# A clear of a scrap tile on GpSimd after each gather in the edge loop of a graph attention layer

**Profiler page.** How to read it: one execution, slowest core, us unless ns; L and a number is a source line. 1 busy time by engine, 2 the same in 40 slices (tenths; PEclk the granted TensorE clock), 3 DMA queues, 4 the chain that set the end, 5 groups by cost and what they waited for, 6 DMA issues and landing times.

```text
span 1349.9 us, 14396 instructions
## 1 busy us (share of the span) xinstructions
PE 1016.4 (75%) x4937; PEld 988.5 (73%) x4937; DVE 565.4 (42%) x1504; ACT 385.1 (29%) x827; POOL 750.2 (56%) x790
## 2 busy tenths in 40 slices
PE   4552778777787777877787778777877787778895
PEld 3352778777787777877787778767877787778895
DVE  4012434444344443443434443534444344444654
ACT  1331222222222223222322132331423232324244
POOL 6265666665666655656565556655655565566100
PEclk9675555555555555555555555555555555555555
DMA  8562544544545435445445335434544543544410
GB/s 199 159 166 62 129 104 124 127 114 126 129 116 140 112 98 137 106 98 130 105 104 141 93 99 132 112 94 112 133 100 98 141 104 93 137 108 104 99 43 15
DMA packets 93767, 153.29 MB, mean 114 GB/s; under 512 B 53005, under 2 KB 71631, under 8 KB 88980
## 3 DMA queue, kind: packets, MB, share of 16 engines
q1 hardware_dynamic: 49856, 73.72, 22.9%
q0 software_dynamic: 37008, 75.28, 21.4%
q10 hardware_dynamic: 6822, 3.31, 1.0%
HBM read 142.26 MB, written 9.98 MB: 113 GB/s over the span
## 4 chain that ended last, share of the span: by engine, by line
PE 48%; another core or an unknown queue 29%; DVE 19%; issue 2%; ACT 1%; DMA 1%; DVEq 0%; SPq 0%
PE ps_q L921 16%; PE ps_e L910 15%; PE ps_seg L931 14%; DVE kq L687 4%; DVE ps_last L701 3%; DVE node_stage L715 3%; DVE kqe L694 3%; DVE node_stage L676 2%; DVE acc_t L730 2%; PE ps_q L858 1%; DMA w_all<-biases_in 1%; PE ps_e L858 1%; PE ps_seg L858 1%; PE ps_last L858 0%
## 5 line engine op out<-in xcount | busy, mean ns | idle before, releaser
L449 POOL DMA_INDIRECT kv<-kv_table,src_idx x750 | 718.5, 958 | 497.6 <-DVE node_stage L715 259.1
L931 PE MATMUL ps_seg<-node_stage 128*104 128x80 f32 x1564 | 312.9, 382 | 243.7 <-DVE node_stage L715 243.7
L931 PEld LDWEIGHTS ps_seg<-node_stage 128*104 128x104 f32 x1564 | 291.8, 291 | 259.1 <-DVE node_stage L715 259.1
L910 PE MATMUL ps_e<-w_all,ea 97*128 97x96 f32 x1564 | 379.3, 424 | 37.0 <-DVE kqe L694 25.8
L910 PEld LDWEIGHTS ps_e<-w_all,ea 97*128 97x128 f32 x1564 | 357.0, 333 | 37.5 <-DVE kqe L694 26.1
L921 PE MATMUL ps_q<-q_win,pick_t 80*128 80x96 f32 x1564 | 376.4, 421 | 5.8 <-issue 5.7
L687 DVE TENSOR_TENSOR kq<-kv,ps_q 128x384 f32<-128x384 f32 x196 | 107.7, 550 | 633.2 <-remote 328.3
L921 PEld LDWEIGHTS ps_q<-q_win,pick_t 80*128 80x128 f32 x1564 | 357.8, 333 | 6.2 <-issue 5.9
L542 ACT ACTIVATE node_stage<-clipped 128x32 f32<-128x32 f32 x196 | 44.9, 229 | 878.7 <-DVE clipped L708 743.0
L533 ACT ACTIVATE distance<-rel_bc,neg_part 80x512 bf16<-80x512 bf16 x196 | 138.3, 705 | 2.6 <-issue 2.5
L536 ACT ACTIVATE pick_t<-distance 80x512 f32<-80x512 bf16 x196 | 123.2, 629 | 6.4
(11 more groups left out here) (66 smaller groups left out, 230.7 us busy)
## 6 DMA issues: line engine op xcount, KB each, us to landing
ea<-ea_t_in SPq DMA_DIRECT2D x49, 768.0 KB
rel_bc<-rel_rows_dram SPq DMA_DIRECT2D x49, 320.0 KB
kv<-kv_table,src_idx POOLq DMA_INDIRECT x750
q_win<-q_table SPq DMA_DIRECT2D x196, 30.0 KB
kv_table<-node_stage SPq DMA_DIRECT2D x5, 960.0 KB, 4.8
x_both<-x_t_in SPq DMA_DIRECT2D x5, 480.0 KB, 8.5
q_table<-node_stage SPq DMA_DIRECT2D x5, 480.0 KB, 6.1
x_both<-x_rows_in ACTq DMA_DIRECT2D x10, 240.0 KB
```

The source lines that it names most:

```text
L449: pool.indirect_dma_start(rows[0:n, :], None, table, bass.IndirectOffsetOnAxis(ap=src_idx[0:n, tile:tile + 1], axis=0)).then_inc(semaphore ...
L910: last = nc.tensor.matmul(ps_e[group % 2][:, t * DIM:(t + 1) * DIM], ea[:, quad % EA_RING, at:at + P], w_e, start=True, stop=True)
L931: last = nc.tensor.matmul(ps_seg[group % 2][0:SUMS, 0:WINDOW], msg[:, group % MSG_RING, t, :], pick[:, group % PICK_RING, t, :], start=(t ...
```

**Timings so far.**

| what | value |
|---|---|
| device time, median of 3 runs | 1352.78 us (1348.68 to 1353.33) |
| profiled execution, its own time | 1351.76 us |
| its span, first to last instruction | 1349.9 us |
| mean granted TensorE clock | 0.520 |
| busy: PE / DVE / ACT / POOL | 1016.4 / 565.4 / 385.1 / 750.2 us |
| gathers of the loop (L449, from `kv_table`) | 750, 958 ns each |
| idle of DVE before `kq` (L687), released by "remote" / by `ps_q` | 328.3 / 296.4 us |
| idle of POOL before a gather, released by DVE's message (L715) | 259.1 us, 60 times |
| longest chain, by engine | PE 48%, another core or an unknown queue 29%, DVE 19% |

**Reference program.**

```python
Q, K, V = x @ Wq + bq, x @ Wk + bk, x @ Wv + bv          # per node, as (N, 8, 12)
E = (edge_attr @ We + be).reshape(-1, 8, 12)              # per edge
score = K[src] * Q[dst] / sqrt(12) * E
score = exp(clip(score.sum(-1, keepdims=True), -5.0, 5.0))
msg = V[src] * score
wV = segment_sum(msg, dst, num_segments=N)
Z = segment_sum(score, dst, num_segments=N)
out = layernorm(x + (wV / (Z + 1e-6)).reshape(N, 96))     # no scale, no shift
```

**Patch.** Behind every gather of the loop GpSimd writes zeros into a tile of 128x128 f32 that nothing reads. Each of these writes waits for the one before it. The gathers of the first 8 groups have none behind them.

```diff
+        spacer = sb("spacer", [P, P], F32)
...
+        e_space = sem("e_space")
...
+            def space(number):
+                if number:
+                    pool.wait_ge(e_space, number)
+                nc.gpsimd.memset(spacer[:], 0.0).then_inc(e_space, 1)
+
             def windowed(streamed):
                 for group in range(EARLY, GROUPS):
                     slot = group % KV_RING
...
                     for t in range(tiles_of(group)):
                         gather(kv[:, slot, t, :], kv_table, group, t, e_kv[slot])
+                        space((group - EARLY) * GROUP_TILES + t)
```

**Predicted.** Waits that follow GpSimd's runs of gathers were taken to bound the loop; with clears, GpSimd itself. 74 us before the loop, 750 x 1.52 = 1140 us of gathers and 30 us at the end gave 1244 us, range 1175 to 1410 us.

**Effect.** The edit saved 1.1% of the run time.

The kernel with the clears takes 1336.33 us (median of 10 runs, 1326.67 to 1341.01) against 1349.93 us before (10 runs, 1347.7 to 1354.29): ratio 0.9887, 95% interval 0.986 to 0.9914. It is 1.1% faster, where 1244 us had been predicted. The profiled execution after took 1326.68 us with a span of 1324.9 us, so it lies at the fast end of its runs: the two profiled spans differ by 25.0 us, the two medians by 13.6 us.

A forecast was written before the change was run, and what follows sets the result against it.

The forecast's parts named there:

- where the wait comes from: At the loop's start 36 gathers hold VectorE for 50.7 us; something behind them serves one in about 1.41 us.
- 18.9 us for three groups in mid-loop: Twelve gathers, then GpSimd's wait for VectorE's message: 6.3 us a group, while TensorE alone needs 4.8 us.
- the size of the added spacing: Per gather in the loop, 0.20 us of clear plus 0.07 us of issue, making the spacing about 1.52 us.
- the terms behind: No backlog above 1.41 us: VectorE's long waits vanish, GpSimd sets the pace, 30 us for last groups and steps.
- The rival of a slower kernel: Stall depends on gather count: 63 runs of twelve each 3.2 us longer, adding 200 us, 1555 us; chance of slower 0.28.

**Why the prediction was wrong.**

- **Main cause of the outcome.** TensorE's semaphore increments are held up in runs of closely spaced gathers and let go about 1.42 us per gather after the start of the run. So VectorE waits for finished matmuls, its messages come late, and GpSimd stops with its ring of 17 groups full. The clear widened the spacing only from 1.252 to 1.336 us, which is still under 1.42 us: 306 of TensorE's 463 recorded increments were over 0.1 us late, against 302 of 494 before. GpSimd's waits for messages fell from 259.1 to 150.3 us, its gathers took 750 x 0.084 = 63 us more, and the median went from 1349.93 to 1336.33 us. With a clear of 128x256, spacing 1.44 us, the waits were 6.3 us and the kernel took 1250.45 us (ratio 0.9259); with 128x384, spacing 1.55 us, 1.3 us and 1292.99 us (0.9598). Only the width of the cleared tile differs between these kernels, and their gathers' spacing with it.
- **Right: where the wait comes from.** The prediction read from 36 gathers and a wait of 50.7 us that something behind the gathers works one off in about 1.41 us and that VectorE gets through when it has drained. Measured over 59 runs of twelve it is 1.415 to 1.426 us from the start of the run. (It took 99.9 us as the time when VectorE's first queries were ready; those are the second group's, the first group's were ready at 96.47 us, which changes nothing in it. Its 18.9 us for three groups in mid-loop holds as well: 59 runs of twelve gathers took 19.06 us on average.) What it lacked is who is held up: TensorE's increments (most often up to 6 us late in mid-loop, 27.6 us at the loop's start), not VectorE itself. In the view of waits a part of these stands under `ps_q`, whose matmuls had long ended, and a part under "remote".
- **Wrong: the step that failed is the size of the added spacing.** It was summed as 0.20 us for the clear and 0.07 us of issue, 0.27 us, giving 1.52 us, over 1.41 us. A clear took 0.22 us, but the idle gap ahead of a gather shrank from 0.30 to 0.17 us with 0.22 us of clear in front of it: 0.084 us in all, a third of the 0.27 us. The row of the gathers showed that gap of 0.30 us, and work in between could hide part of it; the prediction added the clear on top. With a 128x1 clear of 0.12 us, the spacing did not grow at all (1.254 us).
- **Wrong with it: the terms behind.** That VectorE's long waits vanish and that about 30 us follow the last gather hung on a spacing over 1.41 us. The waits still stood, with 565.7 us of idle time in front of `kq`, and 89.4 us followed the last gather. And 1.41 us was no sharp limit: at 1.44 us GpSimd's pauses were gone, but 326 of TensorE's 471 recorded increments were still late and 81 us followed the last gather. At a spacing of 1.55 us no increment was late and 21 us followed; VectorE's idle time did not vanish (652.5 us in front of `kq`), but it now waited for the gathers themselves. The kernel took 1292.99 us; the predicted sum with that spacing, 74 + 750 x 1.55 + 30 = 1267 us, is 2% lower, mainly because 109 of the 750 gathers took over 1.1 us there (999.8 ns on average, against 961 ns). What lengthened them is open.
- **The rival of a slower kernel.** It said that the stall goes by the number of gathers, not by their spacing, and each run of twelve grows by 3.2 us, to 1555 us. It is refuted by the two wider clears. But a part of a slowdown is in the result: clears of 128x1, at an unchanged spacing, cost 2% (1374.79 against 1344.88 us), also when seven of eight do not signal (1378.39 against 1354.63 us). The trace of the first shows TensorE's increments getting through later in more of the runs (VectorE waits over 9 us in front of `kq` 25 times, 9 times before); why is not known. If the 128x128 clears of the change carry the same price, which no run shows, the 1.1% gained are the balance of it and of about 3% from 0.084 us of spacing.
- **Two places of the Trainium skill.** Its page "SBUF — State Buffer", section "Who interferes with whom", says "DMA never contends with a compute engine." For the matmuls themselves this trace agrees: those of `ps_q` take 421 ns (median) in the loop, where the DMA engines are busy 46% of the time, and 421 ns behind the last gather. But TensorE's signals came up to 27.6 us late in runs of gathers; that sentence is about access to the memory and says nothing of signals. Its page "Perfetto Trace Analysis", section "DMA Instruction — SWDGE (GPSIMD)", says that the end shown for a gather is the end of writing its descriptors, not of its transfer. This trace agrees: the last gather of the first run is shown to end at 118.3 us, and its last recorded landing is at 119.93 us.
- **Open.** What is worked off at about 1.42 us per gather is not shown; it is not the gathers' transfers (DMA share 0.00 from 120 to 124 us, with the increment outstanding). Nor is it shown where between 1.44 and 1.55 us of spacing the late increments end. In the wider clears spacing and length of the clear change together, and a gap without a clear was not run; one clear of 128x384 behind every fourth gather, with a quarter of the clears and the same mean spacing as the change, took 0.9933 of the time before, near the change's 0.9887, which speaks for the spacing.

**What to carry to other kernels.**

When an engine waits for a matmul that has ended microseconds ago, or the page names an unknown releaser, compare the end of the producer with the start of the consumer and look at what GpSimd does in between: in this kernel TensorE's signals were held back in runs of twelve and more indirect DMAs. Measure the spacing of the gathers and the rate at which the hold-up clears; if the spacing is below it, slower gathers can make the kernel faster, and a step that stays below it brings little: here 1.336 us gave 1.1% and 1.44 us gave 7.4%, while 1.55 us, without any late signal, gave only 4.0%, because GpSimd itself was then the limit. And work put between two instructions is not simply added to their spacing: look first at the gap that is already there.

**What the runs showed of the hardware that was not expected.**

- Before the change TensorE's increments come up to 6 us late in mid-loop (one 7.4 us) and 27.6 us at the loop's start, while VectorE's and ScalarE's come 0.01 us after their instructions in the same microseconds. GpSimd's own were seen late twice with the 128x1 clears (2.0 and 3.9 us).
- At spacings of 1.25, 1.336 and 1.44 us 61%, 66% and 69% of TensorE's recorded increments in the loop are over 0.1 us late, at 1.55 us none of 514.
- At spacings of 1.25 and 1.336 us the hold-up ends 1.40 to 1.44 us per gather after the start of a run (runs of 12 to 40 gathers), and the kept increments then come 0.09 us apart.
- A clear on GpSimd between two gathers took 0.12, 0.22, 0.33 and 0.43 us for 1, 128, 256 and 384 columns and moved the spacing to 1.254, 1.336, 1.44 and 1.55 us from 1.252 us.
- A clear of 128x1 between gathers made the kernel 2% slower with no change of the spacing (1.252 to 1.254 us), also where only every eighth signals.
